# Gated feed-forward of a two-layer stage: inverse deviations on GpSimd, moments two batches ahead, and other PSUM banks

## The reference, cut to what the change touches

The program computes five stages; the third is this layer, run twice. Its first half is local attention; the change acts on its second half, the gated feed-forward. DIM is 128, HID is 341, DEPTH is 2.

## Time and profile before

| what | value |
|---|---|
| TensorE busy over the span | 2912.6 us (89%) |
| VectorE busy over the span | 2401.1 us (73%) |
| GpSimd busy over the span | 1267.5 us (39%) |
| feed-forward of layer 0, 890 to 940 us: TensorE / VectorE / ScalarE / GpSimd busy, of 50 us | 45.65 / 42.05 / 14.86 / 0.00 us |
| granted TensorE clock in those 50 us | 1.00 of full speed |
| downward plus two upward sets of products per batch (L748, L754, L760), 6 passes each | 96 each, 46.5 + 43.9 + 43.8 us per layer |
| residual addition (L814), 2 operations per batch | 1.51 us together |
| gating product (L822), 3 operations per batch | 2.06 us together |
| moments to norm on VectorE in one batch | starts 936.04 us, norm ends 941.13 us |

### The profile page before, as it was taken

The page is one execution under the profiler, slowest core; times in us unless marked ns, Lnnn a source line. Parts: engine busy times, 40 slices in busy tenths (PEclk is TensorE's granted clock), DMA queues, the critical chain, the costliest instruction groups (busy, mean ns, idle before and its releaser), DMA issues.

```text
span 3276.7 us, 55606 instructions
## 1 busy us (share of the span) xinstructions
PE 2912.6 (89%) x20718; PEld 1616.3 (49%) x20844; DVE 2401.1 (73%) x5167; ACT 1792.0 (55%) x4719; POOL 1267.5 (39%) x1195
## 2 busy tenths in 40 slices
PE   4997899998797799999796799998499999999998
PEld 3993466666442466666443466665133333333332
DVE  8323898986586888987486766663788888888883
ACT  3112577776422577776322566663066767667776
POOL 0001898897101898988100111111223232323221
PEclk9658999999998899999898799999599999999999
DMA  5411111111000111111000111100334243433320
GB/s 144 109 29 71 24 24 36 33 26 36 19 0 20 23 25 35 24 36 35 19 0 23 52 39 39 36 20 23 107 94 120 77 124 83 115 93 110 99 80 15
DMA packets 166445, 173.61 MB, mean 53 GB/s; under 512 B 22620, under 2 KB 153990, under 8 KB 161670
## 3 DMA queue, kind: packets, MB, share of 16 engines
q1 hardware_dynamic: 159774, 166.86, 19.1%
q10 hardware_dynamic: 6400, 3.18, 0.4%
HBM read 85.34 MB, written 55.31 MB: 43 GB/s over the span
## 4 chain that ended last, share of the span: by engine, by line
PE 76%; DVE 11%; ACT 6%; issue 3%; DMA 1%; POOL 1%; SPq 0%; POOLq 0%; ACTq 0%; DVEq 0%
PE ps L486 7%; PE ps L1463 7%; PE ps L104 7%; PE ps L1438 6%; PE ps L1453 6%; PE ps L520 4%; PE ps L506 3%; PE ps L538 3%; PE ps L263 3%; PE ps L498 3%; PE ps L477 3%; PE ps L748 3%; PE ps L754 3%; PE ps L760 3%; DVE h_mx L1643 2%
## 5 line engine op out<-in xcount | busy, mean ns | idle before, releaser
L1643 DVE TENSOR_REDUCE h_mx<-ps 128x1 f32<-128x512 f32 x1024 | 646.2, 682 | 70.1 <-PE ps L1438 69.9
L1568 ACT ACTIVATE h_pt<-ps 128x512 f32<-128x512 f32 x1024 | 549.2, 601 | 221.2 <-PE ps L1453 219.7
L560 ACT ACTIVATE l_pm<-ps,l_nmx 128x128 f32<-128x128 f32 x1024 | 360.6, 378 | 206.3 <-DVE l_nmx L633 206.2
L1438 PE MATMUL ps<-h_ks,h_qs 96*128 96x512 bf16 x1024 | 398.0, 391 | 37.9 <-DMA h_ks<-in_ones 24.2
L1453 PE MATMUL ps<-h_qs,h_ks 96*128 96x512 bf16 x1024 | 387.4, 383 | 2.9 <-ACT h_pt L1568 2.6
L465 POOL TENSOR_TENSOR l_t<-l_t 128x1024 f32<-128x1024 f32 x128 | 302.4, 2362 | 52.7 <-DVE l_t L624 52.7
L486 PE MATMUL ps<-l_wq,R 128*128 128x512 f32 x512 | 261.7, 636 | 64.2 <-DVE l_t L624 44.1
L429 POOL TENSOR_TENSOR l_pm<-l_pm,l_rc 128x1024 f32<-128x1024 f32 x128 | 242.9, 1898 | 133.9 <-DVE l_rc L649 132.4
L1463 PE MATMUL ps<-h_pt,h_va 128*32 128x512 f32 x2048 | 273.2, 606 | 0.0
L458 POOL TENSOR_TENSOR l_t<-l_t,l_inv 128x1024 f32<-128x1024 f32 x128 | 243.6, 1903 | 0.0
L1453 PEld LDWEIGHTS ps<-h_qs,h_ks 96*128 96x128 bf16 x1024 | 98.7, 98 | 279.6 <-ACT h_pt L1568 171.3
(11 more groups left out here) (213 smaller groups left out, 6121.8 us busy)
## 6 DMA issues: line engine op xcount, KB each, us to landing
qk_scratch<-h_part SPq DMA_DIRECT2D x96, 384.0 KB, 3.6
h_qs<-qk_scratch SPq DMA_DIRECT2D x16, 1152.0 KB
h_ks<-qk_scratch SPq DMA_DIRECT2D x16, 1152.0 KB
c_w<-in_taps SPq DMA_DIRECT2D x32, 512.0 KB, 5.3
l_vs<-l_vt SPq DMA_DIRECT2D x32, 512.0 KB, 5.7
l_vs<-l_vt SPq DMA_DIRECT2D x32, 384.0 KB, 3.7
a_xin<-in_x SPq DMA_DIRECT2D x16, 256.0 KB, 5.6
s_scratch<-m_s SPq DMA_DIRECT2D x16, 256.0 KB, 2.0
```

The lines of the kernel that those rows point to most:

```text
L560: ins = a.e.activation(self.PM[:, k, w8, :], ps[:, 4 + half, 128 * (w8 % 4):128 * (w8 % 4) + 128], ACT.Exp, bias=self.nmx[:, k, w8:w8 + 1] ...
L1438: pe.e.matmul(ps[:, at % 3, :], QS[0:KR, k, h, 128 * qt:128 * qt + 128], KS[0:KR, k, h, :], start=True, stop=True).then_inc(self.seen, 1)
L1568: a.e.activation(self.PT[:, key % 2, j, n, :], ps[:, 3 + at % 3, :], ACT.Exp, scale=1.0 / math.sqrt(8.0)).then_inc(self.exp, 1)
L1643: v.e.tensor_reduce(mx[:, b % 2, u:u + 1], ps[:, at % 3, :], AX, ALU.max, negate=True).then_inc(self.maxed, 1)
```

```diff
--- before.py
+++ after.py
@@ -688,11 +688,14 @@
 class Ffn:
 
 
     M = [128, 128, 85]
 
     @classmethod
     def signals(cls, k):
-        names = ("turned", "flipped", "upg", "upr", "done", "put", "gate", "normed", "hid", "radd")
+        names = ("turned", "flipped", "upg", "upr", "done", "put", "gate", "normed", "hid", "radd", "stats", "root")
         return {n: k.sem(f"ffn_{n}") for n in names}
 
     def __init__(self, k, c2, s, layer, R, ident, w1_in, w2_in, cols_in):
@@ -706,8 +709,8 @@
         self.b1 = sb("f_b1", [128, 2, 3])
         self.HN, self.HT = sb("f_hn", [128, 2, NT, 128]), sb("f_ht", [128, 2, T])
         self.GG, self.HH = sb("f_gg", [128, 2, 3, T]), sb("f_hh", [128, 2, 3, T])
-        self.st, self.mv = sb("f_st", [128, NT, 6]), sb("f_mv", [128, NT, 2])
-        self.vt, self.rs, self.tmp = sb("f_vt", [128, NT]), sb("f_rs", [128, NT]), sb("f_tmp", [128, NT])
+        self.st, self.mv = sb("f_st", [128, 2, NT, 6]), sb("f_mv", [128, 2, NT, 2])
+        self.vt, self.rs, self.tmp = sb("f_vt", [128, NT]), sb("f_rs", [128, 2, NT]), sb("f_tmp", [128, NT])
 
     def sync(self, sp):
         w = self.k.weights_in
@@ -728,39 +731,43 @@
         s, ps, o = self.s, self.k.ps, NB * self.layer
 
         def norm(b):
-            pe.wait_ge(s["put"], o + b)
-            flip4(pe, ps[:, 0, :], lambda c: self.R[:, b, 128 * c:128 * c + 128], self.ident, s["turned"])
+            pe.wait_ge(s["normed"], o + b - 1)
+            flip4(pe, ps[:, b % 2, :], lambda c: self.R[:, b, 128 * c:128 * c + 128], self.ident, s["turned"])
 
         def back(b):
             pe.wait_ge(s["normed"], o + b + 1)
-            flip4(pe, ps[:, 0, :], lambda c: self.HN[:, b % 2, c, :], self.ident, s["flipped"])
+            pe.wait_ge(s["put"], o + b)
+            flip4(pe, ps[:, 2, :], lambda c: self.HN[:, b % 2, c, :], self.ident, s["flipped"])
 
         norm(0)
+        norm(1)
         back(0)
         self.weights(pe)
         for b in range(NB + 1):
-            if b + 1 < NB:
-                norm(b + 1)
             if b < NB:
                 pe.wait_ge(s["put"], o + b + 1)
                 for n, m in enumerate(self.M):
-                    pe.wait_ge(s["gate"], 3 * (o + b - 1) + n + 1)
-                    pe.e.matmul(ps[0:m, 2 + n, :], self.W1[:, 341 + 128 * n:341 + 128 * n + m], self.HT[:, b % 2, :],
+                    at = 3 * b + n
+                    pe.wait_ge(s["gate"], 3 * o + at - 1)
+                    pe.e.matmul(ps[0:m, 4 + at % 2, :], self.W1[:, 341 + 128 * n:341 + 128 * n + m], self.HT[:, b % 2, :],
                                 start=True, stop=True).then_inc(s["upg"], 1)
             if b:
                 pe.wait_ge(s["radd"], o + b - 1)
                 for n, m in enumerate(self.M):
                     pe.wait_ge(s["hid"], 3 * (o + b - 1) + n + 1)
-                    ins = pe.e.matmul(ps[:, 1, :], self.W2[0:m, n, :], self.HH[0:m, (b - 1) % 2, n, :],
+                    ins = pe.e.matmul(ps[:, 3, :], self.W2[0:m, n, :], self.HH[0:m, (b - 1) % 2, n, :],
                                       start=(n == 0), stop=(n == 2))
                 ins.then_inc(s["done"], 1)
+            if b + 1 < NB:
+                back(b + 1)
             if b < NB:
                 for n, m in enumerate(self.M):
-                    pe.wait_ge(s["hid"], 3 * (o + b - 1) + n + 1)
-                    pe.e.matmul(ps[0:m, 5 + n, :], self.W1[:, 128 * n:128 * n + m], self.HT[:, b % 2, :],
+                    at = 3 * b + n
+                    pe.wait_ge(s["hid"], 3 * o + at - 1)
+                    pe.e.matmul(ps[0:m, 6 + at % 2, :], self.W1[:, 128 * n:128 * n + m], self.HT[:, b % 2, :],
                                 start=True, stop=True).then_inc(s["upr"], 1)
-            if b + 1 < NB:
-                back(b + 1)
+            if b + 2 < NB:
+                norm(b + 2)
 
     def scalar(self, a):
         s, ps, o = self.s, self.k.ps, NB * self.layer
@@ -769,7 +776,7 @@
         def put(b):
             a.wait_ge(s["flipped"], o + b + 1)
             a.wait_ge(s["upr"], 3 * (o + b - 1))
-            a.e.activation(self.HT[:, b % 2, :], ps[:, 0, :], ACT.Identity, bias=self.lb[:, 0:1],
+            a.e.activation(self.HT[:, b % 2, :], ps[:, 2, :], ACT.Identity, bias=self.lb[:, 0:1],
                            scale=self.lg[:, 0:1]).then_inc(s["put"], 1)
 
         put(0)
@@ -777,32 +784,64 @@
             for n, m in enumerate(self.M):
                 a.wait_ge(s["upg"], 3 * (o + b) + n + 1)
                 a.wait_ge(s["hid"], 3 * (o + b - 1))
-                a.e.activation(self.GG[0:m, b % 2, n, :], ps[0:m, 2 + n, :], ACT.Gelu,
+                a.e.activation(self.GG[0:m, b % 2, n, :], ps[0:m, 4 + (3 * b + n) % 2, :], ACT.Gelu,
                                bias=self.b1[0:m, 1, n:n + 1]).then_inc(s["gate"], 1)
             if b + 1 < NB:
                 put(b + 1)
 
+    def gpsimd(self, g):
+        s, o = self.s, NB * self.layer
+        for b in range(NB):
+            k = b % 2
+            x, y, t = self.vt[:, :], self.rs[:, k, :], self.tmp[:, :]
+            g.wait_ge(s["stats"], o + b + 1)
+            g.wait_ge(s["normed"], o + b - 1)
+            g.settle()
+            g.step(g.e.tensor_scalar(x, self.mv[:, k, :, 1], 1e-5, None, ALU.add))
+            g.settle()
+            g.step(g.e.tensor_scalar(y.bitcast(I32), x.bitcast(I32), -0.5, 1597463007.0, ALU.mult, ALU.add))
+            for last in (False, False, True):
+                g.settle()
+                g.step(g.e.tensor_tensor(t, y, y, ALU.mult))
+                g.settle()
+                g.step(g.e.tensor_tensor(t, t, x, ALU.mult))
+                g.settle()
+                g.step(g.e.tensor_scalar(t, t, -0.5, 1.5, ALU.mult, ALU.add))
+                g.settle()
+                ins = g.e.tensor_tensor(y, y, t, ALU.mult)
+                if last:
+                    ins.then_inc(s["root"], 1)
+                else:
+                    g.step(ins)
+            g.wait_ge(s["root"], o + b + 1)
+
     def vector(self, v):
         s, ps, o = self.s, self.k.ps, NB * self.layer
 
+        def stats(b):
+            k = b % 2
+            v.wait_ge(s["turned"], o + b + 1)
+            v.wait_ge(s["stats"], o + b - 1)
+            for c in range(NT):
+                v.step(v.e.bn_stats(self.st[:, k, c, :], ps[:, k, 128 * c:128 * c + 128]))
+            v.settle()
+            v.wait_ge(s["root"], o + b - 1)
+            for c in range(NT):
+                ins = v.e.bn_aggr(self.mv[:, k, c, :], self.st[:, k, c, :])
+            ins.then_inc(s["stats"], 1)
+
         def norm(b):
             k = b % 2
-            v.wait_ge(s["turned"], o + b + 1)
+            v.wait_ge(s["root"], o + b + 1)
+            v.wait_ge(s["flipped"], o + b - 1)
+            v.wait_ge(s["stats"], o + b + 1)
             for c in range(NT):
-                v.step(v.e.bn_stats(self.st[:, c, :], ps[:, 0, 128 * c:128 * c + 128]))
-            v.settle()
-            for c in range(NT):
-                v.step(v.e.bn_aggr(self.mv[:, c, :], self.st[:, c, :]))
-            v.settle()
-            v.step(v.e.tensor_scalar(self.vt[:, :], self.mv[:, :, 1], 1e-5, None, ALU.add))
-            rsqrt_steps(v, self.rs[:, :], self.vt[:, :], self.tmp[:, :], 0, 11)
-            v.settle()
-            v.wait_ge(s["flipped"], o + b - 1)
-            for c in range(NT):
-                ins = v.e.tensor_scalar(self.HN[:, k, c, :], ps[:, 0, 128 * c:128 * c + 128], self.mv[:, c, 0:1],
-                                        self.rs[:, c:c + 1], ALU.subtract, ALU.mult)
+                ins = v.e.tensor_scalar(self.HN[:, k, c, :], ps[:, k, 128 * c:128 * c + 128], self.mv[:, k, c, 0:1],
+                                        self.rs[:, k, c:c + 1], ALU.subtract, ALU.mult)
             ins.then_inc(s["normed"], 1)
 
+        stats(0)
+        stats(1)
         norm(0)
         self.weights(v)
         for b in range(NB + 1):
@@ -811,16 +850,19 @@
             if b:
                 v.wait_ge(s["done"], o + b)
                 for r, at in HALVES:
-                    ins = v.e.scalar_tensor_tensor(self.R[r, b - 1, at:T + at], ps[r, 1, :], self.b2[r, 0:1],
+                    ins = v.e.scalar_tensor_tensor(self.R[r, b - 1, at:T + at], ps[r, 3, :], self.b2[r, 0:1],
                                                    self.R[r, b - 1, at:T + at], ALU.add, ALU.add)
                 ins.then_inc(s["radd"], 1)
             if b < NB:
                 for n, m in enumerate(self.M):
-                    v.wait_ge(s["upr"], 3 * (o + b) + n + 1)
-                    v.wait_ge(s["gate"], 3 * (o + b) + n + 1)
+                    at = 3 * b + n
+                    v.wait_ge(s["upr"], 3 * o + at + 1)
+                    v.wait_ge(s["gate"], 3 * o + at + 1)
                     v.wait_ge(s["done"], o + b - 1)
-                    v.e.scalar_tensor_tensor(self.HH[0:m, b % 2, n, :], ps[0:m, 5 + n, :], self.b1[0:m, 0, n:n + 1],
```

(6 more changed lines are left out.)

## The result

The changed kernel takes 3330.07 us (median of five, 3322.8 to 3330.15); beside it the kernel before takes 3283.85 us (median of five, 3274.91 to 3287.19). The ratio is 1.0143, with a 95% interval of 1.0124 to 1.0163: slower by about 46 us. The profiled execution took 3330.11 us.

What follows compares the result with a forecast made beforehand. TensorE was taken to bound the feed-forward before, VectorE's loop after, at 10.9 us a batch against 9.69. A loss of 33 us over both layers plus about 1 at each start, less the last move, about 34, gave 3311 us, range 3290 to 3345.

Steps and rivals of the forecast that it cites:

- Direction and mechanism: Feed-forward loop: slower (chance 0.88), as VectorE's norm follows the moments at once and leaves GpSimd's root no VectorE work to hide under.
- The root: GpSimd's 14 steps between moments and norm: 0.2 us each at 4 columns plus 0.08 between steps, near 3.9 us.
- The period: VectorE's feed-forward loop: norm 1.36, addition 1.51, gating 2.06, waiting 0.35, moments 1.4, hand-overs 0.3, root 3.9: 10.9 us against 9.69.
- TensorE's wait for the normed rows: TensorE between turning b+2 and turning it back: 5.2 us of products, while root, moments and norm need 6.7.
- the sum: Both feed-forward layers: 1.2 us for 14 batches each, 33 us, plus about 1 at each start, less the last move: about 34.
- 28 longer batches: Feed-forward loop: 14 batches in each of two layers, each losing 1.2 us, 33 us together.
- about 1 net: Feed-forward starts and end: about 1 us added at each start, less the last move.
- The bound on the gain: TensorE's 0.87 us idle behind ScalarE's move of the turned norm: at most about 0.9 us a batch, 26 over 30 batches.
- The rival: GpSimd's four-column steps take barely 0.1 us: root near 2.5 us, period 9.5, time about 3271 us; faster was given 0.05.

## Why the prediction was right, and which term it missed

**The main cause.** The change took the inverse deviation (the root, for short) from VectorE and gave it to GpSimd, but VectorE's very next step after handing over the moments is the norm that needs the result. With the root on GpSimd, VectorE idles 4.03 us a batch between its last moments and the norm, where its own 12 steps had taken 2.42 us, and the period of a batch grows from 9.69 to 10.90 us. With the root alone put back on VectorE, and all else as changed, the kernel took 3272.1 us instead of 3330.1; with the root left on GpSimd and the moments taken one batch earlier it took 3261.7 us. So the loss comes from where the root stands in the order, right between its operands and its use, and not from the banks. GpSimd's slower steps (3.84 us for the root) set the size of the loss in that place: the period is 10.90 us with GpSimd's root there and 9.29 with VectorE's. With one batch more of lead they cost the loop nothing.

**Direction and mechanism: right.** It was forecast that the moments, though taken ahead, give GpSimd's chain no VectorE work to hide under, as the norm follows them at once, and that VectorE's loop would set the period. The trace shows that wait, 4.03 us a batch, ended by GpSimd's last step.

**The root: right in size.** An estimate of 3.9 us was made from the same chain on 64 columns (5.22 us, in the kernel's local attention) and from how a product shortens with width. Measured: 3.84 us, 14 steps of 0.19 to 0.22 us with 0.08 between them. There was a little luck in it: a product of 0.32 us at 64 columns, less 1.6 ns a column, is 0.22 us at four, and the estimate took 0.2; the measured product takes 0.198. The Trainium skill, in "GPSIMD Engine Reference", section 3.1, says that a GpSimd instruction pays two software dispatch hops where VectorE has one. The trace agrees in direction: a product on 128x4 takes 0.198 us on GpSimd and 0.163 on VectorE; no run here takes the hops apart. Sixteen times fewer columns shortened GpSimd's root only from 5.22 to 3.84 us.

**The period: right.** Forecast 10.9 us against 9.69; measured 10.90 in nine of 13 periods of each layer. TensorE's wait for the normed rows was forecast as 1.5 us, what root, moments and norm (6.7 us) take beyond the products that cover them (5.2); it is 1.71. The 26 periods at 1.21 us more make 31.5 us.

**What the sum lacked: the clock.** The forecast time was 3311 us and the measured one 3330: 19 us more, well inside the stated range of 3290 to 3345. Some 7 of these 19 us are the kernel before, which had measured 3277 us when the forecast was made and has a median of 3284 with two more executions. The other 12 are a loss of 46 us where 34 were forecast (47.7 in the two stages of the profiled executions). The sum had no term for TensorE's granted clock, and gave no reason for leaving it out. Before, that clock read 1.00 through the middle of the stage with an idle 0.87 us a batch; with an idle 1.71 us a batch it fell to the lower level in eight periods of 26, and these took 12.38 us, 1.48 more than the rest: 11.8 us. When that wait was filled with transposes whose output is thrown away, the long periods vanished, the 26 periods lost 11.1 us together and the whole kernel measured 3317.5 us, though VectorE's wait for the root was as long as ever (4.06 us). The Trainium skill, in "TensorE: Matmul & The Clock Gate", Part 1, says that the clock gate follows how busy the engine has recently been, and that its phase varies between runs of one kernel. The first half agrees with the run in which the wait was filled (1.00 in all 26 periods); the second no run here shows. The remaining 4.4 us of the stages' 47.7 lie at their starts and ends. The forecast has 3.4 there, two of its 28 longer batches (2.4) and about 1 net; they were not taken apart.

**The bound on the gain: not exceeded.** At most 0.9 us a batch, 26 us in all, were forecast for taking ScalarE's move off TensorE's path. The root on VectorE with the new banks won 0.40 us a batch and 12 us in all, and GpSimd with a batch more of lead 0.47 us a batch and 22 us in all. The move did leave the path in both, but TensorE's busy time in the two stages rose, from 288.8 us before to 300.5 and 292.1; why was not tested.

**The rival** was that GpSimd's steps on four columns cost barely 0.1 us each, 2.5 us for the root. They cost 0.2, so it fell at its condition. Its price was near: the root on VectorE takes the 2.4 us that it asked for, and the period was 9.29 us (9.5 forecast) and the time 3272 us (3271 forecast).

## What to carry to other kernels

Work handed to another engine is hidden only by what the receiving engine does between the hand-over and the use of the result: count that in each engine's own program order, not in batches of lead. Here the moments stood last in one iteration and the norm first in the next, so a lead of one batch was worth nothing, and one more batch of lead, which needed no further bank, changed 3330 us into 3262. For a chain of small dependent steps count the cost of a step, not its width (0.28 us a step on GpSimd, 0.20 on VectorE). And where TensorE is nearly full, price a new wait twice: once as idle time (it made 31.5 us here) and once in the granted clock (11.8).

## What the runs showed of the hardware beyond what was expected

- With a TensorE wait of 1.71 us in each 10.90 us the granted clock fell in four periods of 13, in both layers, and it read 0.50 right behind the wait in the one that was read in short windows. With a wait of 0.87 us in 9.69 it read 1.00, and so it did with 0.43 us in 10.93, transposes of the identity filling the rest.
- Useless transposes made the kernel faster: 12 of them, 1.47 us a batch, put into TensorE's wait, took 11.1 us off the two stages' periods.
- GpSimd's chain took 3.84 us while VectorE stood idle (changed kernel) and 3.88 us while VectorE worked beside it (moments one batch earlier), with steps of 0.20 us in both.
